# Second attention of a fused transformer kernel: unnormalised exponentials, with the inverse sums spread by TensorE onto the turned outputs

### What is the reference?

```python
    kv_c = kv @ W_kvc
    q_c = q @ W_dq
    ...
    q_rope = _rope(q_rope, lq)
    k_rope = _rope(k_rope, lk)
    scale = 1.0 / np.sqrt(HD + R).astype(np.float32)
    scores = (jnp.einsum('bhqd,bkhd->bhqk', q_nope, k_nope) + jnp.einsum('bhqr,bkr->bhqk', q_rope, k_rope)) * scale
    ...
    good = (k_ids <= qs) & (k_ids >= qs - LOOKBACK)
    scores = jnp.where(good[:, None, :, :], scores, NEG)
    attn = jax.nn.softmax(scores, axis=-1)
    out = jnp.einsum('bhqk,bkhd->bqhd', attn, v).reshape(b, lq, H * HD)
    return out @ W_o
```

### Which lines change?

The exponentials stay unnormalised. Their sums are inverted, and TensorE multiplies each column of inverses, repeated 64 times, with the identity, so that the inverses lie along the columns of PSUM as the turned outputs do; ScalarE copies that to SBUF, and VectorE multiplies the outputs by it while it moves them. The keys are made with the factor -SCALE2 and the mask's sign is turned, so that the row minimum is itself the bias. The rotary halves of two pairs of heads are multiplied in one instruction. The sums and their inverses have four buffers in place of two.

```diff
-                                           ACT.Exp, bias=nmx[:, i % 2, h:h + 1], scale=SCALE2,
-                                           accum_out=esum[:, i % 2, h:h + 1])
+                                           ACT.Exp, bias=mxq[:, i % 2, h:h + 1], scale=-1.0,
+                                           accum_out=esum[:, i % 4, h:h + 1])
...
-                    A.copy(oT[tt][:, 2 * g:2 * g + 2, :].rearrange("p j t -> p (j t)"), ps[:, 6, tt * T:(tt + 1) * T]
-                           ).then_inc(sem("attn2_oT_ready"), 1)
...
+            def move_spread2(p):
+                act.wait_ge(sem("attn2_r_spread"), p + 1)
+                if p >= 2:
+                    act.wait_ge(sem("attn2_oT_ready"), p - 1)
+                A.copy(spread_r[p % 2][:, :], ps[:, 6, T:2 * T]).then_inc(sem("attn2_r_moved"), 1)
...
+            def spread_inverse2(p):
+                pe.wait_ge(sem("attn2_r_ready"), p + 1)
+                if p == 0:
+                    pe.wait_ge(sem("q_fill_read"), ALL_FILLS.index(("rope", 1, 6)) + 1)
+                else:
+                    pe.wait_ge(sem("attn2_oT_ready"), p)
+                for h in range(4):
+                    e, j = h % 2, h // 2
+                    ins = pe.matmul(ps[e * KVC:(e + 1) * KVC, 6, T + j * P:T + (j + 1) * P],
+                                    ersum[:, p % 4, h:h + 1].to_broadcast([P, KVC]), ident[:, :], start=True, stop=True)
+                ins.then_inc(sem("attn2_r_spread"), 1)
...
-                        ins = pe.matmul(o, negid16[:, :], out01[:, tt, :], start=False, stop=True)
+                        ins = pe.matmul(o, posid16[:, :], out01[:, tt, :], start=False, stop=True)
...
-                    pe.wait_ge(sem("attn2_p_ready"), p + 1)
+                    pe.wait_ge(sem("attn_e_ready"), p + 1)
...
-                    if p >= 1:
-                        pe.wait_ge(sem("attn2_oT_ready"), p)
+                    pe.wait_ge(sem("attn2_r_moved"), p + 1)
...
-            ch.do(V.tensor_tensor(KT[:, :], ps[:, 7, 0:S], kcos, ALU.mult))
+            ch.do(V.scalar_tensor_tensor(KT[:, :], ps[:, 7, 0:S], -SCALE2, kcos, ALU.mult, ALU.mult))
...
-                    for hp in (2 * j, 2 * j + 1):
-                        if hp >= 4:
-                            dve.wait_ge(sem("q2_ready"), hp - 3)
-                        for h in range(2):
-                            rows = slice(h * R2, (h + 1) * R2)
-                            ins = V.tensor_tensor(qs[hp % 4][1][KVC:P, h, :], ps[rows, bank, hp % 2 * S:(hp % 2 + 1) * S],
-                                                  qsin[rows, :], ALU.mult)
+                    for h in range(2):
+                        rows = slice(h * R2, (h + 1) * R2)
+                        ins = V.tensor_tensor(qpairs[KVC:P, some, 1, h, :],
+                                              ps[rows, bank, :].rearrange("p (a s) -> p a s", s=S),
+                                              qsin[rows, :].unsqueeze(1).to_broadcast([R2, 2, S]), ALU.mult)
...
-                    ch.do(V.tensor_reduce(mxq[...], ps[...], AX.X, ALU.max))
-                    ch.sync()
-                    V.tensor_scalar(nmx[:, i % 2, :], mxq[:, i % 2, :], -SCALE2, None, ALU.mult
+                    if i >= 2:
+                        dve.wait_ge(sem("attn_e_ready"), i - 1)
+                    V.tensor_reduce(mxq[...], ps[...], AX.X, ALU.min
                                     ).then_inc(sem("attn_max_ready"), 1)
...
-                    ch.do(V.reciprocal(ersum[:, p % 2, :], esum[:, p % 2, :]))
-                    ch.sync()
-                    for h in range(4):
-                        e = E[p % 4][:, h, :]
-                        ins = V.tensor_scalar(e, e, ersum[:, p % 2, h:h + 1], None, ALU.mult)
-                        if h < 3:
-                            ch.do(ins)
-                    ch.sync()
-                    ins.then_inc(sem("attn2_p_ready"), 1)
+                    if p >= 4:
+                        dve.wait_ge(sem("attn2_r_spread"), p - 3)
+                    V.reciprocal(ersum[:, p % 4, :], esum[:, p % 4, :]).then_inc(sem("attn2_r_ready"), 1)
+                p = i - 3
+                if 0 <= p < QUADS:
+                    g, tt = p // 2, p % 2
+                    dve.wait_ge(sem("attn_o_done"), p + 1)
+                    dve.wait_ge(sem("attn2_r_moved"), p + 1)
+                    V.tensor_tensor(oT[tt][:, 2 * g:2 * g + 2, :].rearrange("p j t -> p (j t)"), ps[:, 6, 0:T],
+                                    spread_r[p % 2][:, :], ALU.mult).then_inc(sem("attn2_oT_ready"), 1)
```

More of the change, by code:

```diff
@@ L188, in build @@
         ident16 = sb("ident16", [P, P], BF16)
-        negid16 = sb("negid16", [P, P], BF16)
+        negid16, posid16 = (sb(n, [P, P], BF16) for n in ("negid16", "posid16"))
         rounding = sb("rounding", [P, 2])
@@ L205, in build @@
         Wqr = big([QC, H2, R2])
-        qs = [[big([P, 2, S], at=0 if j == 0 and p == 0 else None) for p in range(2)] for j in range(4)]
+        qpairs = big([P, 4, 2, 2, S], at=0)
+        qs = [[qpairs[:, j, p, :, :] for p in range(2)] for j in range(4)]
         E = [big([P, 4, S]) for _ in range(4)]
@@ L289, in build @@
         out01t = tmp[:, S:2 * S]
-        mxq, nmx, esum, ersum = (sb(n, [P, 2, 4]) for n in ("mxq", "nmx", "esum", "ersum"))
+        mxq, nmx = (sb(n, [P, 2, 4]) for n in ("mxq", "nmx"))
+        esum, ersum = (sb(n, [P, 4, 4]) for n in ("esum", "ersum"))
+        spread_r = [sb(f"spread_r{j}", [P, T]) for j in range(2)]
         own_rows = sb("own_rows", [P, 4])
@@ L631, in _ @@
             query_hi(0)
+            def move_spread2(p):
[3 more added lines that the diff above has]
+                A.copy(spread_r[p % 2][:, :], ps[:, 6, T:2 * T]).then_inc(sem("attn2_r_moved"), 1)
             for i in range(QUADS + 3):
+                if 0 <= i - 3 < QUADS:
+                    move_spread2(i - 3)
                 if SHARE_FROM <= i - 2 < QUADS:
@@ L1013, in _ @@
             pe.wait_ge(sem("KT_hi_ready"), 1)
+            def spread_inverse2(p):
[9 more added lines that the diff above has]
+                ins.then_inc(sem("attn2_r_spread"), 1)
             for i in range(QUADS + 4):
+                if 0 <= i - 3 < QUADS:
+                    spread_inverse2(i - 3)
                 if i < QUADS:
@@ L1054, in _ @@
                         pe.wait_ge(sem("attn2_et_dve"), p - SHARE_FROM + 1)
-                    if p >= 1:
-                        pe.wait_ge(sem("attn2_oT_ready"), p)
+                    pe.wait_ge(sem("attn2_r_moved"), p + 1)
                     turned = ET[tt].rearrange("p (h c) t -> p h c t", c=KD)
                     for e in range(2):
-                        o = ps[e * KVC:(e + 1) * KVC, 6, tt * T:(tt + 1) * T].rearrange("p (j t) -> p j t", t=P)
+                        o = ps[e * KVC:(e + 1) * KVC, 6, 0:T].rearrange("p (j t) -> p j t", t=P)
                         for c in range(KD):
@@ L1340, in _ @@
             ch.do(V.tensor_scalar(negid16[:, :], ident16[:, :], NEG, None, ALU.mult))
+            ch.do(V.tensor_scalar(posid16[:, :], ident16[:, :], -NEG, None, ALU.mult))
             ch.do(V.tensor_tensor(owner[:, :], ident[:, 0:32], ident[:, 32:64], ALU.add))
@@ L1630, in _ @@
             dve.wait_ge(sem("kparts_turned"), 1)
-            ch.do(V.tensor_tensor(KT[:, :], ps[:, 7, 0:S], kcos, ALU.mult))
+            ch.do(V.scalar_tensor_tensor(KT[:, :], ps[:, 7, 0:S], -SCALE2, kcos, ALU.mult, ALU.mult))
             ch.sync()
-            V.tensor_tensor(KT_sin, ps[:, 7, S:2 * S], ksin, ALU.mult).then_inc(sem("kparts_ready"), 1)
+            V.scalar_tensor_tensor(KT_sin, ps[:, 7, S:2 * S], -SCALE2, ksin, ALU.mult, ALU.mult
+                                   ).then_inc(sem("kparts_ready"), 1)
             move_xnT("moe1")
@@ L1652, in read_fill2 @@
                 else:
-                    for hp in (2 * j, 2 * j + 1):
-                        if hp >= 4:
-                            dve.wait_ge(sem("q2_ready"), hp - 3)
-                        for h in range(2):
-                            rows = slice(h * R2, (h + 1) * R2)
-                            ins = V.tensor_tensor(qs[hp % 4][1][KVC:P, h, :], ps[rows, bank, hp % 2 * S:(hp % 2 + 1) * S],
-                                                  qsin[rows, :], ALU.mult)
-                            if (hp, h) != (2 * j + 1, 1):
-                                ch.do(ins)
+                    if j >= 2:
+                        dve.wait_ge(sem("q2_ready"), 2 * j - 2)
+                    some = slice(2 * j % 4, 2 * j % 4 + 2)
+                    for h in range(2):
[3 more added lines that the diff above has]
+                                              qsin[rows, :].unsqueeze(1).to_broadcast([R2, 2, S]), ALU.mult)
+                        if h == 0:
+                            ch.do(ins)
                     ch.sync()
@@ L1688, in _ @@
             read_fill2(rope1)
-            for i in range(QUADS + 2):
+            for i in range(QUADS + 3):
                 if i < QUADS:
```

(8 more changed lines are left out.)

### Where does the old version spend its time?

The page is one execution under the profiler, slowest core; times in us unless marked ns, Lnnn a source line. Parts: engine busy times, 40 slices in busy tenths (PEclk is TensorE's granted clock), DMA queues, the critical chain, the costliest instruction groups (busy, mean ns, idle before and its releaser), DMA issues.

```text
span 351.9 us, 5195 instructions; the slowest of 8 cores (348.1 to 351.9 us)
## 1 busy us (share of the span) xinstructions
PE 288.8 (82%) x1818; PEld 227.2 (65%) x1818; DVE 229.3 (65%) x591; ACT 160.2 (46%) x334; POOL 137.7 (39%) x96
## 2 busy tenths in 40 slices
PE   1066589889986879599982899999898897899996
PEld 0032455679855767376672699999585675478885
DVE  5758956858748787826287777777597596454121
ACT  0475555434112546425670255555232555166652
POOL 2000624018101433400092388886421820039980
PEclk9998859999997889679997799999999999999999
DMA  7999824745100000000044065446309000287600
GB/s 190 257 279 348 281 90 135 191 50 179 46 0 2 0 0 3 0 0 3 0 132 139 9 191 175 141 116 189 141 31 323 7 0 0 96 264 236 213 1 15
DMA packets 13565, 39.36 MB, mean 112 GB/s; under 512 B 2603, under 2 KB 4139, under 8 KB 13323
## 3 DMA queue, kind: packets, MB, share of 16 engines
q1 hardware_dynamic: 13539, 39.04, 37.4%
HBM read 38.90 MB, written 0.13 MB: 111 GB/s over the span
## 4 chain that ended last, share of the span: by engine, by line
PE 53%; DVE 21%; issue 3%; ACT 2%; POOL 2%; DVEq 0%; POOLq 0%; ACTq 0%
PE ps L942 14%; PE ps L954 7%; PE ps L1187 6%; PE ps L1203 4%; PE ps L1027 3%; PE ps L1072 3%; DVE big L1707 2%; PE ps L1111 2%; DVE h_hi L1623 2%; PE ps L1061 2%; PE ps L1099 2%; DVE ps L1619 2%; DVE small L1617 1%; DVE mxq L1693 1%; DVE big L1658 1%
## 5 line engine op out<-in xcount | busy, mean ns | idle before, releaser
L419 POOL TENSOR_TENSOR rounded<-raw,rounded 128x768 fp32r<-128x768 f32 (+1 forms) x43 | 74.7, 1748 | 52.6 <-ACT rounded L491 52.5
L942 PE MATMUL ps<-x_hi,rounded 128*128 128x256 f32 x312 | 52.5, 291 | 0.5 <-ACT x_hi L509 0.5
L412 POOL TENSOR_TENSOR rstd<-rtmp,neghalf 128x2 f32<-128x2 f32 (+1 forms) x10 | 7.4, 738 | 106.6 <-DVE rtmp L1243 83.0
L942 PEld LDWEIGHTS ps<-x_hi,rounded 128*128 128x128 f32 x312 | 43.6, 195 | 1.1 <-DVE x_hi L1295 0.7
L491 ACT CAST rounded<-raw 128x768 fp32r<-128x768 f32 (+1 forms) x43 | 33.6, 794 | 19.4 <-PE ps L954 18.8
L954 PE MATMUL ps<-rounded,h_hi 128*128 128x256 f32 x172 | 30.0, 298 | 5.4 <-DVE h_hi L1623 5.2
L595 ACT ACTIVATE small<-ps 128x256 f32<-128x256 f32 x43 | 16.5, 385 | 34.1 <-PE ps L942 34.0
L942 PE MATMUL ps<-x_lo,rounded 128*128 128x256 f32 x156 | 31.9, 287 | 0.0
L1617 DVE TENSOR_TENSOR small<-ps,small 128x256 f32<-128x256 f32 x43 | 18.1, 421 | 18.3 <-ACT small L595 13.6
L954 PEld LDWEIGHTS ps<-rounded,h_hi 128*128 128x128 f32 x172 | 24.2, 197 | 8.6 <-DVE h_hi L1623 8.5
L766 PE MATMUL ps<-zero,ident 128*128 128x512 bf16 x110 | 26.2, 393 | 0.0
(11 more groups left out here) (308 smaller groups left out, 632.5 us busy)
## 6 DMA issues: line engine op xcount, KB each, us to landing
raw<-in_moe_w SPq DMA_DIRECT2D x35, 384.0 KB, 3.9
big<-in_moe_w SPq DMA_DIRECT2D x10, 768.0 KB, 7.3
raw<-in_moe_w SPq DMA_DIRECT2D x6, 768.0 KB, 7.2
big<-in_Wo SPq DMA_DIRECT2D x1, 2048.0 KB, 15.9
raw<-in_moe_w SPq DMA_DIRECT2D x8, 256.0 KB, 2.6
big<-in_WuqT SPq DMA_DIRECT2D x1, 768.0 KB, 11.5
big<-in_w1T SPq DMA_DIRECT2D x1, 704.0 KB, 7.6
big<-in_w3T SPq DMA_DIRECT2D x1, 704.0 KB, 10.2
```

Of the source, the lines that this page charges most:

```text
L419: G.tensor_tensor(w_lo[n % SPLIT][:, 0:width], raw[:, n % RAW, 0:width], w_hi[n % SPLIT][:, 0:width].bitcast(F32), ALU.subtract).then_inc( ...
L942: ins = pe.matmul(ps[:, c % GU, j * T:(j + 1) * T], w[j][:, k, :], v[:, k, :], start=(i == 0), stop=(i == len(passes) - 1))
```

### How fast was the old version?

| what | us |
|---|---|
| median of 3 runs (351.94 to 354.29) | 353.74 |
| the profiled execution: its span on the slowest core, core 1 | 351.9 |
| spans of the 8 cores | 348.1 to 351.9 |
| PE busy in the span | 288.8 (82%) |
| DVE busy | 229.3 (65%) |
| ACT busy | 160.2 (46%) |
| POOL busy | 137.7 (39%) |
| the rounds of the second attention, first scores to last output product | 110.8 to 173.25 |

### What was expected?

TensorE was taken to bound the second attention where it has work. Waits 6.3, clock 4 and side changes 1, less 5 for new products and 1 exposed, gave 5.3 us won: 348.5 us, from 344.5 to 352.0.

### Faster or slower?

Faster: a run takes 1.1% less time than it did.

| | before | after |
|---|---|---|
| median, us (4 runs each) | 353.39 | 350.12 (349.56 to 351.16) |
| ratio after / before | | 0.9893, 95% interval 0.9848 to 0.9939 |
| profiled execution: span on the slowest core (core 1 in both) | 351.9 | 347.8 |
| attention stage, median of the 8 cores | 60.3 | 57.3 |
| from there to the end of the span, median of the 8 cores | 178.3 | 178.7 |

A forecast was written before the change was run, and what follows sets the result against it.

The forecast's parts named there:

- over 1%: Whole kernel: faster by over 1%, chance 0.72; within 1% 0.20, slower by over 1% 0.08.
- the waiting: Second attention: TensorE's two idle waits for VectorE's scaling of the exponentials go, about 6.3 us won.
- the slow clock: Some 10 us at half speed after TensorE's second wait: a busier TensorE gets back roughly 4 us.
- the waits around the new products: ScalarE's copy and VectorE's product, uncovered in the first rounds and at the very end, expose about 1 us.
- the side changes: Separate bias dropped and four rotary multiplies made two: together perhaps 1 us won.
- the spreads: TensorE's four new f32 products in each of eight rounds: 0.6 us a round, 5 us in all added.
- The 4.2 us wait: TensorE idle 4.21 us before the turns at 145.44, ended by VectorE's scaling; the change removes it.
- The 2.1 us wait: TensorE idle 2.08 us before the turns at 126.58, ended by VectorE's scaling; the change removes it.
- the scalings: Four VectorE scalings of exponentials take 1.14 us undisturbed, 3.11 and 5.21 us where GpSimd runs beside them.

### Why was the prediction right, and which of its terms were mis-sized?

The forecast was 348.5 us, from 344.5 to 352.0, clearly faster. Measured were 350.1 us, a ratio of 0.9893 (0.9848 to 0.9939). Direction and range held; the gain was 3.8 us by the ratio where 5.3 was forecast, and "over 1%" was met only just, with an interval that reaches below it. That it came so near is in part luck, since errors cancel: the waiting was put 2 us too high, the slow clock and the waits around the new products 1 us too low each. In the stage the measured terms are 9.4 us won with the scaling (4.2 of waiting, the rest mostly clock), less 4.7 of new work and 1.9 of new waits, and 0.3 for the side changes: 3.1 us, where 3.0 were measured. The rest of the gain is a start of the stage that was 1.1 us earlier, less 0.4 us behind it.

**The main cause.** TensorE, which bounds the stage, stood idle for VectorE's scaling of the exponentials and then ran at its 1.2 GHz level behind the wait; the change removes both and pays for it with TensorE's own new products, which spread the inverse sums. Left out of the kernel before with nothing in its place, the scaling freed 9.4 us of the stage (60.3 to 50.9 on the median core) and 2.1% of the time. Left out of the kernel after, the spreads freed 6.0 us (57.3 to 51.3) and 1.4%. The small difference between two large terms is what the swap brings: made alone, with the separate bias and the four rotary multiplies left as they were, it gave 0.9970 (0.9949 to 0.9990). In the stage the swap alone does nearly all (60.3 to 57.6 us, with the side changes 57.3), but by the time of the whole kernel the larger part of the gain came with the two side changes, the bias taken from the row minimum itself and the rotary multiplies joined two by two: alone on the kernel before they gave 0.9927 (0.9892 to 0.9962), and on top of the swap another 0.77% (0.9893 / 0.9970), 2.7 us, with about 1.8 us of uncertainty from the two intervals.

**The waits: right in kind, over-counted on most cores.** The prediction counted 6.3 us in two waits, 2.1 and 4.2, from the slowest core's trace. The 4.2 us wait was on all eight cores, and without the scaling it was gone. The 2.1 us wait was on three of the eight; on the other five TensorE waited as long for GpSimd's low parts of the queries, and the kernel after still waits 0.8 to 2.1 us there on every core.

**Why the scalings took so long: held up.** Four scalings take 1.14 us alone, and 5.21 us in the round in which GpSimd works through four operations of its own, 139.19 to 144.35 on core 3. VectorE's row reduction from PSUM took 1.22 to 1.23 us throughout, beside GpSimd too. No run took GpSimd's work away, so that the slowing is read from the rows alone. The rows agree with the Trainium skill, "SBUF — State Buffer", section "SBUF: two separate sides", which says that the port pair shared by VectorE and GpSimd is an exclusive lock and not a split of bandwidth.

**The slow clock: right in kind, and larger than forecast.** The prediction gave it 4 us. In the kernel before the granted clock was 0.66 in 140 to 155 us on core 3, and full there once the scaling was left out; of the 9.4 us of stage, 4.2 are the wait on that core's turns and most of the other 5.2 is clock. Part is lost again later: in 175 to 200 us the kernel after had a granted clock of 0.73 to 0.84 on the four cores where before had 0.86.

**The spreads: the work right, the waits mis-sized.** Work was forecast at 0.6 us a round and measured at 0.59 us. The waits around them, with the copy and the product, were forecast at 1 us and measured at 1.9: 0.63 and 0.75 us for VectorE's product, 0.56 us for ScalarE's last copy. With the spreads moved behind the scores the first two vanished and the stage was 1.3 us shorter, though the whole kernel's time showed no gain (0.9897).

**The side changes: the step that failed.** The prediction gave the separate bias and the shorter rotary multiplies "perhaps 1 us"; alone on the kernel before they measured 2.6 us (1.3 to 3.8). The prediction counted only the work of VectorE that they save, and not what it does to a wait and to the clock behind it. They shorten VectorE's work between the scores and the scaling by 0.8 us (3.72 to 2.91), and the wait from 4.21 to 3.42 us, and the slow stretch behind it was shorter too: the clock in 140 to 155 us rose from 0.66 to 0.77 on core 3, and the stage from first to last was 3.6 us shorter. That a shorter wait always shortens the slow stretch is not shown: with the bias change alone the wait was 3.8 us and the slow stretch as long as before. Once the swap has removed that wait this path is not open, and the stages without and with the side changes differ by only 0.3 us (57.6 to 57.3); there most of the side changes' 2.7 us lies ahead of the stage and behind it. Ahead of it, 0.4 us are the shorter rotary work: TensorE waits 2.3 us instead of 2.7 for the low parts of the first queries, on every core. The rest is open: the start of the first scores moved between kernels by 1 to 2 us in either direction (median 112.4 with the side changes alone, 110.3 with all), and the kernel with the swap alone had a slow stretch of some 3 us about 126 us behind the stage on all eight cores, with which they took 179.7 to 179.9 us there, where seven cores of the kernel after took 178.4 to 178.8. What brings that stretch the traces do not explain.

### What carries over to other kernels?

A wait of the engine that bounds a stage is priced with the slow clock that follows it: here 4.2 us of waiting carried 9 us of stage, and cheap changes that shortened it by 0.8 us took 3.6 us off the stage, where a swap that removed it and put 4.7 us of new work on the same engine took 2.7. Before moving work onto the bounding engine, try the cheap changes that shorten the wait. And read a wait on every core before it is counted: the slowest core had one that five of eight did not.

### What did the runs show of the hardware?

- The length of a slow stretch differs between cores that waited equally long: behind a wait of 4.21 us the clock was low for some 7 us on three cores and 10 us on five, behind one of 3.78 us (the bias change alone) for as long, 7 us on three and 10 us on five, and behind one of 3.40 us (both side changes) for some 3 us on four cores and 7 us on the other four.
- Two engines that work on different data at the time can still hold each other up: one VectorE scaling of 128x256 takes 0.29 us alone (1.14 / 4) and 1.30 us beside GpSimd (5.21 / 4), whose own operations take 1.27 us each.
- Four f32 products of 64 rows by 128 columns, placed in alternate halves of the partitions, take 0.59 us at the full clock; two of 128 rows by 256 columns take 1.06 us. The trace has two records for each such product (x8 and x4).
- Time that is won in one stage can be lost in a later one: of 9.4 us won in the stage without the scaling 7.4 were left at the end. All its cores had some 3 us at the low clock about 126 us behind the stage, which no core of before had, and took 179.7 us there, where before took 178.3 (medians).
